# Weight tiles moved by 64 and 192 bytes in SBUF, in a mixture-of-experts layer that TensorE bounds

**Profiler page.** One profiled execution on the slowest core, in us unless ns is written; L12 is line 12 of the kernel. 1 busy time (PEld: TensorE's weight loads), 2 busy tenths in 40 slices (PEclk: granted clock), 3 DMA queues, 4 the chain that ended last, 5 costly groups with the idle time before them and its releaser, 6 DMA issues.

```text
span 2456.9 us, 27415 instructions
## 1 busy us (share of the span) xinstructions
PE 2443.2 (99%) x11368; PEld 2012.2 (82%) x11368; DVE 1372.8 (56%) x2637; ACT 462.6 (19%) x735; POOL 53.3 (2%) x36
## 2 busy tenths in 40 slices
PE   8999999999999999999999999999999999999999
PEld 6888888888888888888888888888888888888887
DVE  8755546455554656546555464555546465465443
ACT  3211111111211121111111121112111211111111
POOL 0000000000000000000000000000000000000000
PEclk9999999999999999999999999999999999999999
DMA  5222022211222113121220223112221131212210
GB/s 185 90 85 100 28 90 83 102 67 51 75 85 92 67 51 119 41 92 67 86 98 27 91 80 105 67 51 71 89 92 67 51 115 45 92 67 67 78 47 26
DMA packets 127516, 189.55 MB, mean 77 GB/s; under 512 B 16032, under 2 KB 80800, under 8 KB 127392
## 3 DMA queue, kind: packets, MB, share of 16 engines
q1 hardware_dynamic: 127392, 187.80, 22.3%
HBM read 146.03 MB, written 41.75 MB: 76 GB/s over the span
## 4 chain that ended last, share of the span: by engine, by line
PE 98%; DVE 1%; DMA 1%; ACT 0%; issue 0%; POOL 0%; SPq 0%; DVEq 0%; POOLq 0%
PE y_ps L473 16%; PE y_ps L474 16%; PE y_ps L475 16%; PE z_ps L454 16%; PE z_ps L455 16%; PE z_ps L456 16%; PE g_ps L313 1%; PE z_ps L431 0%; DMA rows<-rows_dram 0%; DMA x_raw<-in_x 0%; DMA rows_dram<-wrow 0%; PE z_ps L894 0%; POOL rstd L280 0%; DVE res L530 0%; DVE h_lo L512 0%
## 5 line engine op out<-in xcount | busy, mean ns | idle before, releaser
L501 DVE SCALAR_TENSOR_TENSOR hid<-z_ps,b_sb,rows 128x512 f32<-128x512 f32 x583 | 435.9, 748 | 871.7 <-PE z_ps L456 745.7
L508 ACT ACTIVATE h_hi<-hid 128x512 fp32r<-128x512 f32 x588 | 369.7, 631 | 1737.2 <-DVE hid L501 1731.7
L473 PE MATMUL y_ps<-h_lo,w_hi 128*128 128x512 f32 x1764 | 686.5, 389 | 0.6 <-DVE h_lo L512 0.6
L475 PE MATMUL y_ps<-h_hi,w_hi 128*128 128x512 f32 x1764 | 686.2, 389 | 0.0
L474 PE MATMUL y_ps<-h_hi,w_lo 128*128 128x512 f32 x1764 | 686.2, 389 | 0.0
L454 PE MATMUL z_ps<-x_lo,w_hi 128*128 128x512 f32 x1737 | 677.7, 390 | 0.0
L455 PE MATMUL z_ps<-x_hi,w_lo 128*128 128x512 f32 x1737 | 676.2, 389 | 0.0
L456 PE MATMUL z_ps<-x_hi,w_hi 128*128 128x512 f32 x1737 | 675.8, 389 | 0.0
L512 DVE SCALAR_TENSOR_TENSOR h_lo<-hid,h_hi 128x512 fp32r<-128x512 f32 x588 | 400.9, 682 | 2.9 <-ACT h_hi L508 2.7
L473 PEld LDWEIGHTS y_ps<-h_lo,w_hi 128*128 128x128 f32 x1764 | 331.1, 188 | 70.4 <-DVE h_lo L512 1.0
L475 PEld LDWEIGHTS y_ps<-h_hi,w_hi 128*128 128x128 f32 x1764 | 331.1, 188 | 68.9
(11 more groups left out here) (102 smaller groups left out, 322.8 us busy)
## 6 DMA issues: line engine op xcount, KB each, us to landing
rows<-rows_dram SPq DMA_DIRECT2D x48, 1280.0 KB, 8.1
x_raw<-in_x SPq DMA_DIRECT2D x62, 588.0 KB, 6.0
res<-in_x SPq DMA_DIRECT2D x18, 768.0 KB, 5.6
out<-res SPq DMA_DIRECT2D x17, 768.0 KB, 4.3
rows_dram<-w_in SPq DMA_DIRECT2D x30, 98.0 KB
w_in<-in_w SPq DMA_DIRECT2D x3, 576.0 KB, 10.6
res<-in_x SPq DMA_DIRECT2D x2, 744.0 KB, 6.6
out<-res SPq DMA_DIRECT2D x2, 744.0 KB, 4.0
```

Source lines behind the costliest of these rows:

```text
L473: nc.tensor.matmul(y, w2_hi[:, e, k, ms], h_lo[:, slot], start=first, stop=False)
L475: ins = nc.tensor.matmul(y, w2_hi[:, e, k, ms], h_hi[:, slot], start=False, stop=last)
L501: nc.vector.scalar_tensor_tensor(hid[:, q % HIDS], z_ps[:, q % ZB], b1_sb[:, e, k:k + 1], coef, ALU.add, ALU.mult).then_inc(scaled, 1)
L508: nc.scalar.activation(h_hi[:, q % RING], hid[:, q % HIDS], ACT.Relu).then_inc(hhi_ready, 1)
```

**Starting point.**

- time, median of 3: 2458.68 us
- the three runs: 2458.65, 2458.68, 2459.15 us
- span of the profiled execution: 2456.9 us
- TensorE, products: 2443.2 us busy (99%)
- TensorE, weight loads: 2012.2 us busy (82%)
- VectorE: 1372.8 us (56%)
- ScalarE: 462.6 us (19%)
- DMA queues: 22.3% of 16 engines' span
- granted TensorE clock, every stretch from 0 to 2457 us: 1.00

**Reference program.**

```python
def _L0_conv_ref(x, gate_w, gate_b, w1, b1, w2, b2):     # x is the normalised input
    x_flat = x.transpose(0, 2, 3, 1).reshape(-1, c)
    scores = softmax(x_flat @ gate_w + gate_b, -1)
    top_v, top_i = top_k(scores, K)                      # K = 2 of E = 4
    top_w = softmax(top_v, -1)
    wmap = top_w.T.reshape(K, b, h, w)
    present = (top_i[:, :, None] == arange(e)[None, None, :]).any(0)
    coef = einsum('ke,kbhw->ebhw', present, wmap)
    hdn = relu(einsum('bchw,edc->ebdhw', x, w1) + b1)    # E = 4, HID = C = 384
    y = einsum('ebdhw,eod->ebohw', hdn, w2) + b2
    return einsum('ebohw,ebhw->bohw', y, coef)

x = x + _L0_conv_ref(_gn(x), ...)
```

**Modification.** A constant SKEW of 16 elements (64 bytes) is put behind each expert's block of w1_hi except the last, so that expert e's block begins 64 x e bytes later than before. w1_hi grows by 3 x 64 = 192 bytes per partition, and the tiles declared behind it begin 192 bytes later. The four weight tiles are now lists with one view per expert; the places that use them index the list. The instructions and their order are the same.

```diff
+SKEW = 16
...
-        w1_hi = sb("w1_hi", [P, E, NJ, HID], f32r)
-        w1_lo = sb("w1_lo", [P, E, NJ, HID], f32r)
-        w2_hi = sb("w2_hi", [P, E, NK, C], f32r)
-        w2_lo = sb("w2_lo", [P, E, NK, C], f32r)
+        w1_hi_flat = sb("w1_hi", [P, E * NJ * HID + (E - 1) * SKEW], f32r)
+        w1_hi = [w1_hi_flat[:, e * (NJ * HID + SKEW):e * (NJ * HID + SKEW) + NJ * HID].rearrange(
+            "p (j d) -> p j d", j=NJ) for e in range(E)]
+        w1_lo_all = sb("w1_lo", [P, E, NJ, HID], f32r)
+        w2_hi_all = sb("w2_hi", [P, E, NK, C], f32r)
+        w2_lo_all = sb("w2_lo", [P, E, NK, C], f32r)
+        w1_lo, w2_hi, w2_lo = [[w[:, e] for e in range(E)] for w in (w1_lo_all, w2_hi_all, w2_lo_all)]
...
-                    nc.tensor.matmul(z, w1_hi[:, e, j, ks], lo, start=(j == 0), stop=False)
-                    nc.tensor.matmul(z, w1_lo[:, e, j, ks], hi, start=False, stop=False)
-                    ins = nc.tensor.matmul(z, w1_hi[:, e, j, ks], hi, start=False, stop=(j == NJ - 1))
+                    nc.tensor.matmul(z, w1_hi[e][:, j, ks], lo, start=(j == 0), stop=False)
+                    nc.tensor.matmul(z, w1_lo[e][:, j, ks], hi, start=False, stop=False)
+                    ins = nc.tensor.matmul(z, w1_hi[e][:, j, ks], hi, start=False, stop=(j == NJ - 1))
...
-                    nc.tensor.matmul(y, w2_hi[:, e, k, ms], h_lo[:, slot], start=first, stop=False)
-                    nc.tensor.matmul(y, w2_lo[:, e, k, ms], h_hi[:, slot], start=False, stop=False)
-                    ins = nc.tensor.matmul(y, w2_hi[:, e, k, ms], h_hi[:, slot], start=False, stop=last)
+                    nc.tensor.matmul(y, w2_hi[e][:, k, ms], h_lo[:, slot], start=first, stop=False)
+                    nc.tensor.matmul(y, w2_lo[e][:, k, ms], h_hi[:, slot], start=False, stop=False)
+                    ins = nc.tensor.matmul(y, w2_hi[e][:, k, ms], h_hi[:, slot], start=False, stop=last)
```

More of the change, by code:

```diff
@@ L407, in weight_lo @@
             dve.wait_ge(whi_ready[which], e + 1)
-            nc.vector.tensor_tensor(lo[:, e].rearrange("p j d -> p (j d)"), src[e],
-                                    hi[:, e].rearrange("p j d -> p (j d)").bitcast(f32),
+            nc.vector.tensor_tensor(lo[e].rearrange("p j d -> p (j d)"), src[e],
+                                    hi[e].rearrange("p j d -> p (j d)").bitcast(f32),
                                     ALU.subtract).then_inc(ready, 1)
@@ L428, in mm1_early @@
                     for j in range(NJ):
-                        w = (w1_hi, w1_lo)[term[0] == "l"][:, u, j, ks]
+                        w = (w1_hi, w1_lo)[term[0] == "l"][u][:, j, ks]
                         x = (x_hi, x_lo)[term[1] == "l"][:, 0, j]
@@ L742, in weight_hi @@
                 act.wait_ge(loaded[e], 16)
-                nc.scalar.copy(hi[:, e].rearrange("p j d -> p (j d)"), src[e]).then_inc(whi_ready[which], 1)
+                nc.scalar.copy(hi[e].rearrange("p j d -> p (j d)"), src[e]).then_inc(whi_ready[which], 1)
             weight_hi(0, 0)
@@ L893, in _ @@
                 for k in range(NK):
-                    nc.tensor.matmul(z_ps[:, k], w1_hi[:, 0, j, k * P:(k + 1) * P], x_hi[:, 0, j],
+                    nc.tensor.matmul(z_ps[:, k], w1_hi[0][:, j, k * P:(k + 1) * P], x_hi[:, 0, j],
                                      start=(j == 0), stop=False)
```

**Outcome.** Change in run time: +1.4%.

The kernel after takes 2494.02 us (2493.91 to 2494.51, four runs), beside 2458.66 us of the kernel before in the same series: 1.0144 times as long, 95% interval 1.0131 to 1.0156. It is 35.4 us slower. The span grew from 2456.9 to 2492.2 us, by 35.3.

A forecast was written before the change was run, and what follows sets the result against it. TensorE was taken to bound the kernel, at 226.7 ns per product. The change adds no instruction, byte or wait, and step and load were expected to show nothing, so the terms sum to 0: 2458.7 us, range 2453 to 2463.

The forecast's parts named there:

- What bounds the kernel: TensorE, with 98% of the span: 10,584 products starting every 226.7 ns make 2399 us of the 2457 us span.
- That only the step or the load under it can carry the change, and that the load has slack: Only TensorE's 226.7 ns step or its weight load counts; loads of 186 to 188 ns could grow by over 39 ns unseen.
- That the step is a fixed cost and no collision of addresses: TensorE's 226.7 ns step, equal for both layers and with VectorE and ScalarE working or not, was read as fixed per product.
- The way to slower that was named: Loads off the 512-byte grid fetch one more 64-byte piece, holding columns 23.5 ns on 9,702 products: 228 us, 2687 us; slower 0.09.
- The way to faster that was named: Every step on the grid contains a collision; losing 13.3 ns on 9,702 products gives 2330 us; faster by over 0.2%: 0.13.

**Why the prediction was wrong.**

The prediction was 2458.7 us, no change, with a range of 2453 to 2463 us and a chance of 0.09 for slower; the kernel took 2494.02 us, 35.4 more.

The main cause: the change moved the weights by 64, 128 and 192 bytes against the columns that TensorE streams while it loads them, and a step of TensorE is longer on average at every distance tried that is not a multiple of 256 bytes. Moving the weights alone by 192 bytes cost 24 us (2482.41), moving weights and columns together by 192 cost nothing (2458.86), moving the columns alone by 192 cost 69 us (2527.3), and the same skew with 256 bytes in place of 64 cost nothing (2459.19).

**What bounds the kernel: right.** TensorE starts products without a wait, and the time is the number of products times the distance from start to start. The products' busy time grew by 35.2 us and the span by 35.3, with the same 27,415 instructions.

**That only the step or the load under it can carry the change, and that the load has slack: right, and not enough.** Loads kept their median of 188 ns, so the 39 ns of slack was never used. The step grew without a longer load.

**That the step is a fixed cost and no collision of addresses: this is the step that failed.** The argument was that all steps were equally long, for x and for h, with other engines busy or not. But every slice of weights and every stretch of columns in the kernel before began on one grid of 512 bytes, so all 10,584 products had the same distance modulo 256. Equal steps under one equal condition say nothing on what another would do. Off the grid the steps differ from one to the next and come back in the same order in tile after tile: in the second layer of the kernel after, with all weights at 192 bytes, the steps of most units (a unit is the 27 products of one layer, tile and expert) average 225.8, 229.2 and 231.7 ns by turns, which sum to 686.7 in place of 680.0.

**The way to slower that was named: right in direction, wrong in trigger and size.** It had loads off the 512-byte grid hold the columns for 23.5 ns on 9,702 products, 228 us. Lying off an absolute grid costs nothing (2458.86 us with everything moved). Moves by 256, 512 and 768 bytes, the first and the last of them off the 512-byte grid, cost nothing either (2459.19 us). The measured 35.4 us, spread over all 10,584 products, are 3.3 ns each. By the recorded starts 22.6 us fell in the first layer, where high and low parts lie at unequal offsets (6.24, 6.26 and 6.29 us a unit of 27 products for experts 0 to 2, in place of 6.12), and 12.6 us in the second, where all lie at 192 (6.18). Prices of single offsets do not always add up where high and low parts differ: expert 0 has only its low parts moved, 9 loads of 27, which at the price of 192 bytes (0.06 us for 27 loads) would give 6.14 us and not 6.24, while expert 1, with 18 loads at 64 bytes (0.18 us for 27) and 9 at 192, would come to 6.26, as measured.

**The way to faster that was named**, that the step on the grid holds a collision which an offset removes, found no support: at 16, 32, 64, 96, 128, 192, 320 and 384 bytes a unit took between 6.18 and 6.32 us, never under 6.12.

The Trainium skill, "SBUF — State Buffer", section "Who interferes with whom", gives TensorE two independent read ports, one for the moving operand and one for weight loads, and says "PE and ACT never wait on anyone." That reading would make the change cost nothing, as the prediction had it. The traces disagree with that reading: with the weights 192 bytes off the columns a unit takes 6.18 us, with the columns 192 bytes off the weights 6.30, in place of 6.12, and nothing else in the program differs but where tiles lie. The measurement decides.

What stays open: why 192 bytes cost a third of what 64 cost (0.06 and 0.18 us a unit), why the effect outlasts a load (with the first layer's high parts alone skewed, five steps of a second-layer unit on the grid, behind a first-layer unit with high parts at 128 bytes, took 1.16 us in place of 1.13), which would bear on unequal high and low parts, and which part of the chip lengthens the step; the traces record starts, not the reads.

**What to carry to other kernels.**

When weight loads run beside streaming products, as the float32r ones here, lay the stationary and the moving tiles at the same offset modulo 256 bytes in SBUF, and treat any small tile declared between them, or a padding of 64 bytes, as a change to every step. Other types and shapes were not tried. A step that is equally long everywhere shows only that all products share one condition; look at what that condition is before calling the cost fixed. To test a suspected address effect, move one operand, then the other, then both.

**What the runs showed of the hardware that was not expected.**

For products of 128 x 128 float32r weights with 512 columns at the full clock, the step depends on the distance between weights and columns in SBUF, with a period of 256 bytes as far as it was tried (0, 256, 512 and 768 bytes take equally long, so do 64 and 320, and 128 and 384). At multiples of 256 it is 226.7 ns; at 192 bytes it is 228.9 ns on average (6.18 us / 27) and at the other offsets tried, 16 bytes among them, 232.6 to 234.1 (6.28 and 6.32 us / 27). The sign counts: weights 192 bytes above the columns cost 24 us, columns 192 bytes above the weights 69 us. Single steps at one offset differ (225.8 to 231.7 ns at 192 bytes, 228.3 to 240.8 at 128) but repeat in the same order in tile after tile. The load itself does not grow: its median is 188 ns at 0, and 188 with the columns 192 bytes above the weights.
